# Setup of a Mamba-2 head loop: output weights scaled on ScalarE instead of GpSimd, convolution taps of B and C ahead of the softplus

## What was changed

GpSimd no longer multiplies the output weights. ScalarE does it, in 32 activations of 128 x 256 with a scale per partition, behind the tanh and ahead of the copies out of PSUM. GpSimd halves the small tables after its first selection pass instead of at the end. ScalarE evacuates B and C ahead of the three passes of the softplus instead of behind them. VectorE adds the taps of B and C first, then closes the softplus, multiplies by `A`, closes the silu, and runs the scans behind that. TensorE turns `dt`, then makes the products of B and C, and turns `cum` last.

```diff
@@ gpsimd @@
                     pool.wait_ge(tables, 4 + r)
+                    if r == 0:
+                        pool.wait_ge(vec_loaded, 48)
+
+                        pool.tensor_scalar(chip.m2_vec[:, :, :], chip.m2_vec[:, :, :], 0.5, None, ALU.mult).then_inc(vec_ready, 1)
+                        pool.tensor_scalar(chip.m2_nw[:, :], chip.m2_nw[:, :], 0.5, None, ALU.mult).then_inc(vec_ready, 1)
                 pool.tensor_copy(chip.m2_mask[:, :], mask_f[:, :]).then_inc(tables, 1)
                 pool.tensor_copy(chip.m2_ident[:, :], chip.ident[:, :]).then_inc(tables, 1)
-                pool.wait_ge(vec_loaded, 48)
-
-                pool.tensor_scalar(chip.m2_vec[:, :, :], chip.m2_vec[:, :, :], 0.5, None, ALU.mult).then_inc(vec_ready, 1)
-                pool.tensor_scalar(chip.m2_nw[:, :], chip.m2_nw[:, :], 0.5, None, ALU.mult).then_inc(vec_ready, 1)
                 pool.wait_ge(vec_ready, 2)
-                pool.wait_ge(wo_loaded, 16)
-                pool.tensor_tensor(chip.m2_wo[:, :, :], chip.m2_wo[:, :, :],
-                                   chip.m2_nw[:, :].unsqueeze(2).to_broadcast([P, M2_CT, D]), ALU.mult).then_inc(wo_scaled, 1)
-                pool.wait_ge(wo_scaled, 1)
@@ tensor @@
+                pe.wait_ge(dt_ready, 1)
+                turn(0, soft)
                 pe.wait_ge(bc_ready, 2)
...
                 m.then_inc(cb_made, 1)
+                pe.wait_ge(cum_ready, BATCH * 2)
+                turn(1, cum)
@@ scalar @@
+                act.wait_ge(bc_made, 2)
+                act.wait_ge(vec_ready, 2)
+                for which in range(2):
+
+                    vec = chip.m2_vec[:, M2_CT + which, :]
+                    act.activation(conv[:, which, :, :].rearrange("p b t -> p (b t)"),
+                                   ps_bc[:, which, :, :].rearrange("p a t -> p (a t)"), ACT.Identity,
+                                   scale=vec[:, 3:4], bias=vec[:, 4:5]).then_inc(evacuated, 1)
                 act.wait_ge(z_ready, 2)
                 act.activation(soft[:, :, :], z[:, :, :], ACT.Abs).then_inc(abs_ready, 1)
...
                 act.activation(soft[:, :, :], soft[:, :, :], ACT.Ln, bias=1.0).then_inc(ln_ready, 1)
...
                 act.activation(tanh[:, :, :], conv[:, :, :, :].rearrange("p w b t -> p w (b t)"), ACT.Tanh).then_inc(tanh_ready, 1)
+                act.wait_ge(wo_loaded, 16)
+                for ct in range(M2_CT):
+                    act.activation(chip.m2_wo[:, ct, :], chip.m2_wo[:, ct, :], ACT.Copy,
+                                   scale=chip.m2_nw[:, ct:ct + 1]).then_inc(wo_scaled, 1)
+                act.wait_ge(wo_scaled, M2_CT)
                 act.wait_ge(tok_made, 2)
@@ vector: the two blocks below (softplus and scans) stood ahead of the taps @@
                     m.then_inc(conv_ready, 1)
+                dve.wait_ge(ln_ready, 1)
+                dve.scalar_tensor_tensor(out=soft[:, :, :], in0=z[:, :, :], scalar=0.0, in1=soft[:, :, :],
+                                         op0=ALU.max, op1=ALU.add).then_inc(dt_ready, 1)
+                dve.wait_ge(dt_ready, 1)
+                dve.wait_ge(a_ready, 1)
+                for group in range(2):
+                    then_wait(dve.tensor_scalar(z[:, group, :], soft[:, group, :], a[:, group:group + 1], -1.0,
+                                                ALU.mult, ALU.mult))
                 dve.wait_ge(tanh_ready, 1)
...
                                              op0=ALU.add, op1=ALU.mult).then_inc(bc_ready, 1)
+
+                dve.wait_ge(ones_ready, 1)
+                for group in range(2):
+                    for b in range(BATCH):
+                        span = slice(b * SEQ, (b + 1) * SEQ)
+                        dve.tensor_tensor_scan(cum[:, group, span], run_ones[:, :], z[:, group, span], 0.0,
+                                               ALU.mult, ALU.add).then_inc(cum_ready, 1)
```

More of the change, by code:

```diff
@@ L681, in _, with turn @@
                 pe.wait_ge(z_ready, 2)
-                for n, (source, ready) in enumerate(((soft, dt_ready), (cum, cum_ready))):
-                    pe.wait_ge(ready, 1 if n == 0 else BATCH * 2)
+                def turn(n, source):
                     for t in range(TILES):
@@ L707, in _ @@
                                    ACT.Identity, bias=dt_bias[:, group:group + 1]).then_inc(z_ready, 1)
[L708 to L713, removed]
                 act.wait_ge(bc_made, 2)
@@ L721, in _ @@
                                    scale=vec[:, 3:4], bias=vec[:, 4:5]).then_inc(evacuated, 1)
+                act.wait_ge(z_ready, 2)
+                act.activation(soft[:, :, :], z[:, :, :], ACT.Abs).then_inc(abs_ready, 1)
+                act.wait_ge(abs_ready, 1)
+                act.activation(soft[:, :, :], soft[:, :, :], ACT.Exp, scale=-1.0).then_inc(e_ready, 1)
+                act.wait_ge(e_ready, 1)
+                act.activation(soft[:, :, :], soft[:, :, :], ACT.Ln, bias=1.0).then_inc(ln_ready, 1)
                 act.wait_ge(conv_ready, 2)
                 act.activation(tanh[:, :, :], conv[:, :, :, :].rearrange("p w b t -> p w (b t)"), ACT.Tanh).then_inc(tanh_ready, 1)
+                act.wait_ge(wo_loaded, 16)
[3 more added lines that the diff above has]
+                act.wait_ge(wo_scaled, M2_CT)
                 act.wait_ge(tok_made, 2)
@@ L739, in _ @@
                 dve.tensor_tensor(chip.m2_x_parts[1][:, :, :], chip.x_feat[:, :, :], chip.m2_x_parts[0][:, :, :], ALU.subtract)
[L741 to L754, removed]
                 dve.wait_ge(vec_ready, 2)
```

## What the kernel has to compute

```python
proj = hidden_states @ in_proj_w
...
y = lax.conv_general_dilated(xt, conv_w[:, None, :], ...)      # 4 taps, causal
hbc = jax.nn.silu(y + conv_b[None, :, None]).transpose(0, 2, 1)
...
dt = jax.nn.softplus(dt + dt_bias)
A = -jnp.exp(A_log)
dA = dt_c * A[None, None, None, :]
cum = jnp.cumsum(dA, axis=2)
...
scores = jnp.einsum('bcihn,bcjhn->bcijh', C_c, B_c) * decay * dt_c[:, :, None, :, :]
...
hidden = hidden * lax.rsqrt(var + EPS) * norm_w
return hidden @ out_proj_w
```

## Baseline

| | before |
|---|---|
| time, median of 3 runs | 1602.91 us (1599.72 to 1603.09) |
| profiled execution, its own time | 1598.17 us |
| its span in the trace | 1596.2 us |
| mean granted TensorE clock | 0.934 |
| TensorE busy | 1402.2 us, 88% |
| VectorE busy | 1116.1 us, 70% |
| ScalarE busy | 938.3 us, 59% |
| GpSimd busy | 815.8 us, 51% |
| setup block of the first stage | about 2 to 65 us of the span |

### One profiled run, no edit

How to read it: one execution, slowest core, us unless ns; L and a number is a source line. 1 busy time by engine, 2 the same in 40 slices (tenths; PEclk the granted TensorE clock), 3 DMA queues, 4 the chain that set the end, 5 groups by cost and what they waited for, 6 DMA issues and landing times. The chain is left out here.

```text
span 1596.2 us, 23375 instructions
## 1 busy us (share of the span) xinstructions
PE 1402.2 (88%) x7336; PEld 915.9 (57%) x7336; DVE 1116.1 (70%) x1687; ACT 938.3 (59%) x1944; POOL 815.8 (51%) x631
## 2 busy tenths in 40 slices
PE   4499999999999955585999998599998999999984
PEld 1377878777777732332554563255555855556653
DVE  4666666676666647369799965979998666664545
ACT  3277777767777721145998932599894334443431
POOL 8178787877887834500798950069896100000001
PEclk8699999999999975798999999889999999999995
DMA  4011111111111010100000000030001200000001
GB/s 172 27 34 33 34 39 33 33 34 33 33 33 33 26 42 29 66 0 27 33 1 1 1 1 0 0 122 1 1 1 34 74 1 1 1 1 1 1 1 32
DMA packets 19418, 42.59 MB, mean 27 GB/s; under 512 B 4492, under 2 KB 7764, under 8 KB 18580
## 3 DMA queue, kind: packets, MB, share of 16 engines
q1 hardware_dynamic: 19348, 41.70, 8.0%
HBM read 40.65 MB, written 1.05 MB: 26 GB/s over the span
## 5 line engine op out<-in xcount | busy, mean ns | idle before, releaser
L913 POOL TENSOR_TENSOR m2h_G<-m2h_G,m_cb 128x768 f32<-128x768 f32 x128 | 233.6, 1825 | 78.7 <-ACT m2h_G L949 78.6
L1105 DVE SCALAR_TENSOR_TENSOR m2h_conv<-m2h_ps_x,m_vec,m2h_conv 128x506 f32<-128x506 f32 (+2 forms) x192 | 143.0, 745 | 114.3 <-ACT m2h_conv L959 106.0
L949 ACT ACTIVATE m2h_G<-m2h_ps_diff,m_minus_cum_tok 128x256 f32<-128x256 f32 (+1 forms) x512 | 173.3, 422 | 29.5 <-PE m2h_ps_diff L1025 29.0
L1564 POOL TENSOR_TENSOR bmr_state<-bmr_state,bmr_c_row 128x512 f32<-128x512 f32 x128 | 159.8, 1276 | 25.0 <-DVE bmr_state L1625 24.9
L1564 POOL TENSOR_TENSOR fmr_state<-fmr_state,fmr_c_row 128x512 f32<-128x512 f32 x128 | 159.4, 1275 | 25.6 <-DVE fmr_state L1625 25.5
L117 POOL TENSOR_SCALAR ran_ln_var_eps<-ran_ln_mean_var 128x2 f32<-128x2 f32 x4 | 1.0, 253 | 284.7 <-DVE ran_ln_mean_var L110 284.7
L1684 PE MATMUL fmr_ps_y<-fmr_state,ident 128*128 128x512 f32 x256 | 126.7, 595 | 0.2
L1684 PE MATMUL bmr_ps_y<-bmr_state,ident 128*128 128x512 f32 x256 | 126.5, 594 | 0.2
L992 PE MATMUL m2h_ps_out<-m_wo,m2h_hidden 128*128 (+1 forms) x512 | 120.8, 379 | 0.0
L1625 DVE TENSOR_TENSOR_SCAN fmr_state<-fmr_decay,fmr_ps_inp 128x512 f32<-128x512 f32 x96 | 110.3, 1200 | 11.7 <-PE fmr_ps_inp L1672 8.3
L1625 DVE TENSOR_TENSOR_SCAN bmr_state<-bmr_decay,bmr_ps_inp 128x512 f32<-128x512 f32 x96 | 110.2, 1199 | 11.6 <-PE bmr_ps_inp L1672 8.2
(11 more groups left out here) (397 smaller groups left out, 3571.8 us busy)
## 6 DMA issues: line engine op xcount, KB each, us to landing
m2h_w<-in_m_w SPq DMA_DIRECT2D x64, 256.0 KB, 2.6
raw_w<-in_ra_w SPq DMA_DIRECT2D x8, 768.0 KB, 5.5
m_wo<-in_m_wo SPq DMA_DIRECT2D x1, 4096.0 KB, 14.2
af_factors<-in_L_ffn_factors SPq DMA_DIRECT2D x1, 2048.0 KB, 9.3
raw_w_r<-in_ra_w_r SPq DMA_DIRECT2D x8, 176.0 KB, 3.3
x_feat<-in_x_feat SPq DMA_DIRECT2D x1, 1024.0 KB, 4.9
x_tok<-in_x_tok SPq DMA_DIRECT2D x1, 1024.0 KB, 6.9
bm_w_xz<-in_fm_w_xz SPq DMA_DIRECT2D x1, 1024.0 KB, 5.7
```

What stands on the lines that cost most here:

```text
L913: pool.tensor_tensor(G[:, q, b, :, :], G[:, q, b, :, :], chip.m2_cb[:, 2 * half + b, :].unsqueeze(1).to_broadcast([P, 2, M2_BLOCKS]), ALU. ...
L949: e = act.activation(G[:, q, b, h, lo:hi], ps_diff[:, n % 2, lo:hi], ACT.Exp, bias=chip.m2_minus_cum_tok[:, 4 * half + 2 * b + j, h, bass. ...
L1105: m = dve.scalar_tensor_tensor(out=out, in0=ps_x[:, :].rearrange("p (b t) -> p b t", b=2)[:, :, 0:SEQ - back], scalar=chip.m2_vec[:, bass. ...
L1564: pool.tensor_tensor(state[:, j, :], state[:, j, :], c_row[:, S % 2, :], ALU.mult).then_inc(read_ready, 1)
```

## Expected

VectorE's chain was taken to bound the setup, ending at 54.6 us instead of 65.07 (10.5 us), or 9.3 us if ScalarE ended last. Taking 10.3 us gave 1602.9 - 10.3 = 1592.6 us, range 1589.3 to 1596.0.

## Timing with the edit

New time over old: 0.9932, so faster.

| | before | after |
|---|---|---|
| time, median of 4 runs each | 1602.12 us (1599.72 to 1603.09) | 1589.34 us (1588.8 to 1593.99) |
| ratio, with 95% interval | | 0.9932 (0.9913 to 0.9952) |
| profiled execution, its own time | 1598.17 us | 1593.99 us |
| its span in the trace | 1596.2 us | 1591.6 us |
| VectorE's last instruction in the setup ends | 65.07 us | 56.12 us |

The kernel is 0.7% faster, between 0.5 and 0.9%, by the ratio in the table; the two medians alone give 0.9920, inside the same interval.

What follows compares the result with a forecast made beforehand.

Steps and rivals of the forecast that it cites:

- the softplus step of VectorE: Setup: 10.03 us, held up 7.9 by GpSimd's scaling; with the scaling off GpSimd it needs about 2.1 us.
- the convolution taps of B and C: Setup, VectorE: 7.67 us moved into idle time, starting at 26.5 us and ending near 34.2 us.
- its wait for the tanh: Setup, VectorE: a wait of 1.98 us that goes, the tanh (38 us) being ready in time.
- the prediction's sum of VectorE's chain: Setup: from 34.8 us, 2.1 us of softplus plus 17.65 us of old chain; ends at 54.6 us, 10.5 us earlier.
- ScalarE's 32 steps: Setup, scaling from 38 us: 15.2 us at 475 ns each unpipelined, ScalarE ending at 55.8 us, gain cut to 9.3.
- The feared loss: Before the head loop TensorE idles longer; clock at half some 20 us longer costs 10 us; chance 0.05 within 0.2%.

Runs made afterwards that it cites:

- second comparison: The changed kernel, unaltered, run again beside seven runs of the kernel before on the same chip: 1594.37 us, ratio 0.9946.

## Review

### Why the prediction was right

The prediction said 1592.6 us, 10.3 us less, all of it in the setup of the first stage: the softplus step of VectorE, held up by GpSimd's scaling of the output weights, would be free, the convolution taps of B and C would move into VectorE's wait, and its wait for the tanh would go. The kernel took 1589.34 us by the median of four runs (0.9932, interval 0.9913 to 0.9952), and 1594.37 in a second comparison (0.9946, 0.9928 to 0.9963). The mechanism and the stage were right. The closeness of the time is partly luck: VectorE left the setup 8.95 us earlier, 1.35 us less than forecast, while the median fell by 12.8 us, 2.5 us more than forecast, and 1589.34 us lies only 0.04 us above the lower end of the stated range (1589.3 to 1596.0). The second comparison's 9.25 us fit the setup's share.

**The main cause.** One instruction of VectorE stood still for 7.74 us. The step that closes the softplus reads two operands from SBUF. It started at 27.74 us, while a multiplication on GpSimd, also on SBUF, ran from 21.77 to 35.63 us, and it ended at 37.77 us: 10.03 us for a step that takes 2.29 us after the change. VectorE's chain sets the end of the setup, and nothing of the head loop starts before that end, so a microsecond saved there can come off the kernel. VectorE left the setup at 56.12 us instead of 65.07: 8.95 us, or 0.56% of the time.

**In the new order, the move to ScalarE adds nothing.** The prediction gave the freed step to the move: the scaling leaves GpSimd, so the stall goes. With the new order alone, and the long multiplication left on GpSimd, the setup ended at 55.77 us and the kernel took 1593.11 us, a ratio of 0.9926 (0.9909 to 0.9943) to before. In the new order the softplus step comes after GpSimd is done, and the taps, which read one operand from PSUM and one from SBUF, ran beside GpSimd at 7.71 us against 7.70 without it. With the move alone, in the old order, the setup ended at 58.42 us and the ratio was 0.9948 (0.9930 to 0.9965). From the end of the projections of B and C to VectorE's last instruction it is 39.75 us before, 32.00 with the move alone, 29.39 with the order alone and 29.38 with both. The two parts remove the same wait, so their gains do not add. The prediction's own numbers had it: GpSimd's scaling ends at 35.63 us, and the new order puts the softplus step at 34.8 us, so only about 0.8 us of the stall would have been left with the scaling where it was.

**The mechanism is turns between instructions.** With GpSimd's work left where it was but cut into 32 instructions, the softplus step took 2.51 us while GpSimd had 16 us of work left. The GpSimd piece behind it took 2658 ns instead of 612. If the two had shared a bandwidth, or if GpSimd's work as a whole came first, the step would have been slowed beside all the pieces that were left; instead each engine stopped once, for the other's instruction. The Trainium skill, page "SBUF — State Buffer", section "SBUF: two separate sides", says that the shared ports are an exclusive lock and that whichever engine starts first has them for its whole instruction. Its section "Who interferes with whom" says that a VectorE instruction with two SBUF inputs contends with a GpSimd instruction that reads SBUF, and that a VectorE instruction with one SBUF input outside the two-port modes does not contend. The rows of the softplus step (10.03, 2.29 and 2.51 us) and of the taps (7.71 and 7.70 us) agree with all three.

**The order's own share.** Beyond the freed step (7.74 us), the new order drops the 1.98 us in which VectorE had waited for the tanh, lets it start 1.07 us sooner after the projections, and costs 0.27 us of waiting for the last pass of the softplus: 10.52 us together, less 0.15 in how the instructions join. The 7.7 us of the taps are not a gain of that size: they did not disappear into a wait but changed places with the softplus step, which now starts 8.3 us later. The prediction spoke of a filled wait too, but its sum ran from the end of the softplus passes and so did not count the taps as a gain. Measured from the end of the projections of B and C (25.32 us before, 26.74 after) to VectorE's last instruction, the setup shrank from 39.75 to 29.38 us, by 10.37 us; the prediction's sum of VectorE's chain had 10.5.

**The sum's missing 1.5 us.** The prediction had VectorE's chain end at 54.6 us; it ended at 56.12. Of this, 1.42 us lie in TensorE's projections, ahead of that chain. The first 16 of them took 8.45 us before and 9.71 after, and began 0.15 us later. Four further traces have 8.46, 9.46, 9.62 and 10.00 us; 8.46 and 9.46 are from two kernels whose instructions up to there are those of the kernel before, so the spread needs no change. The three traces of the new order have 9.62, 9.71 and 10.00 us and the three of the old order 8.45, 8.46 and 9.46; whether the new order also adds to them is open with so few. At first a weight load and its matmul come every 0.85 us, then every 0.43, and the number of slow ones varies from execution to execution. The prediction took the row of one trace as fixed.

**ScalarE's 32 steps.** The prediction bounded the scaling on ScalarE at 475 ns a step, 15.2 us, without overlap, by which ScalarE would end last and the gain shrink to 9.3 us; it expected some overlap. The steps took 492 ns each but overlapped, 399 ns from one start to the next, 12.87 us in all, and ScalarE ended 1.63 us ahead of VectorE. By the Trainium skill, page "ScalarE: Activation LUTs", section "What ACT_TABLE_LOAD costs", an activation takes 186 ns and 0.833 ns per element, each pointer operand adds about 93 ns, and activations back to back overlap by about 93 ns. The estimate by these figures is 186 + 93 + 0.833 x 256 = 492 ns for one step and 399 from start to start; the trace agrees with both.

**The feared loss did not come.** The prediction's strongest rival was TensorE's clock: it idles longer ahead of the head loop (9.37 us instead of 4.99), and the clock could have stayed at half for some 20 us longer, which would have cost 10. The loop starts at the lower level (0.50) in both kernels; the upper one comes 8.64 us into the loop before and 10.06 after, 1.42 us later, which is 0.7 us at half speed by estimate. The loop took 513.9 us after the change, 512.6 in the one trace of before, and 513.9 in the old order with the scaling in pieces. All five traces with 513.9 to 514.1 us also have a stretch of about 3.4 us at the lower clock near 350 us (1.7 us by the same estimate), which the trace of before has not; so most of the 1.3 us need not come from the change, and one trace of before cannot settle it.

**The spread around the gain.** The medians differ by 12.8 us in one comparison and 9.25 in the other, around the 8.95 us of the setup. Two later stages each come in two lengths, 3 to 4 us apart, as TensorE's granted clock rises sooner or later behind a pause. That the first comparison came out above the setup's share is then a matter of which executions had which. The mean granted clock of each execution of the changed kernel goes with its time: 0.938 or 0.939 in the three near 1589 us, 0.935 or 0.936 in the two near 1592, 0.933 at 1593.99, 0.931 or 0.932 in the two near 1597. But only two of these eight were traced, so this last step is argued, not shown.

### What to carry to other kernels

When a VectorE instruction with two SBUF operands takes several times its usual time, look for a GpSimd instruction that ends where it suddenly finishes: its cost is what is left of that instruction, not a share of a bandwidth. The cheapest cure is order: put work that ran undisturbed here, with one operand in PSUM, beside the long GpSimd instruction, and the rest behind it. Moving the GpSimd work is a second cure of the same wait, and on top of the order it added nothing. Cutting it, tried in the old order alone, gave part of the gain back, since the later multiplications and scans of VectorE met pieces. Before adding up a reordering, ask what each moved step displaces: work that changes places fills no wait.

### What the runs showed of the hardware

- The scans and the multiplications by a per-partition scalar contend with GpSimd too: eight scans of 96 x 256 took 7.66 us beside the pieces against 4.76 alone, two multiplications of 96 x 1024 took 2.00 against 1.53, though they have only one large operand in SBUF.
- The same GpSimd multiplication costs 13.86 us as one instruction of 128 x 8192 and 612 ns for each of 32 pieces of 128 x 256. Undisturbed, a piece started every 0.57 us (seven between 21.77 and 25.76 us), which makes 18.2 us for 32 by estimate; with the turns it was 24.31.
- The blocked step ended 2.14 us after GpSimd let go, though it takes 2.29 us undisturbed, so about 0.15 us of it had been done while it waited. A subtraction of VectorE at the head of the setup (128 x 2048, two SBUF operands) shows the same: it started at 11.93 us, GpSimd's selection pass beside it ended at 14.21, and it ended at 16.36, 2.15 us later. The next selection pass of GpSimd took 5.69 us instead of 3.83. After the change the subtraction took 5.60 us instead of 4.43, at no cost, since VectorE idles behind it.
- TensorE's first projections took between 8.45 and 10.00 us in six traces, while the granted clock of the records reads 1.00 over all of that stretch; here the records do not show what the durations do.
